# A graph layer on one core: a ring of eight gathered row tiles, the root product in two halves, and nine of these products kept for later

## What was changed

The ring `rows` has eight slots (the upper four lie where `wy` lay); `highs`, `sel` and the copies of the sums keep four. The root product z is cut in two halves of two matmuls, and one segment sum is put behind each half. Of the 79 products 3 run ahead of the first sum, 67 are spread over 79 blocks of two sums, and 9 run after the last sum: two ahead of the mending matmuls, seven behind. In the layers after the first z goes to two other PSUM tiles. The split of the next Wl is divided: two passes ahead of the mending addition, two after it, one after the last z. Wr is loaded from ScalarE's queue.

```diff
+FIRST, LATE = 3, 9
+RING = 8
...
-        rows = sb("rows", [P, 4, D])
+        rows = sb("rows", [P, RING, D])
+        wy_at = rows_at + 16 * D
...
+        def psZ(l, s):
+            return (psY[s] if l == 0 else (psH, psM)[s])[:, :]
...
+        def sum_blocks():
+            due = FIRST
+            for b in range(NT):
+                upto = FIRST + (b + 1) * (NT - FIRST - LATE) // NT
+                nodes = [(t // 2, t % 2) for t in range(due, upto)]
+                due = upto
+                yield nodes, [(t // 4, t % 4) for t in (2 * b, 2 * b + 1) if t < ET]
+
+        def late_nodes():
+            return [(t // 2, t % 2) for t in range(NT - LATE, NT)]
...
             def gather_edge(i, c, l):
                 t, g, n = at(i, c, 4)
-                used = l * uses(g) + n
-                pool.wait_ge(seg_ps[g], used)
-                pool.indirect_dma_start(out=rows[:, g, :], out_offset=None, in_=y_d,
+                if t >= RING:
+                    pool.wait_ge(seg_ps[g], l * uses(g) + n + 1 - RING // 4)
+                pool.indirect_dma_start(out=rows[:, t % RING, :], out_offset=None, in_=y_d,
...
# TensorE, each layer
-                for node, edges in edge_blocks(pe):
+                for t in range(1, FIRST):
+                    z_product(t // 2, t % 2, l)
+                for nodes, edges in sum_blocks():
+                    for half, e in enumerate(edges):
+                        for node in nodes:
+                            z_half(*node, l, half)
+                        segment_sum(*e, l)
+                    if len(edges) == 1:
+                        for node in nodes:
+                            z_half(*node, l, 1)
+
+                late = late_nodes()
+                for node in late[:2]:
                     z_product(*node, l)
-                    for e in edges:
-                        segment_sum(*e, l)
-
...
                     mm.then_inc(mend_ps, 1)
+                for node in late[2:]:
+                    z_product(*node, l)
...
# ScalarE, each block
+                for nodes, edges in sum_blocks():
+                    ahead = two_on(edges)
+                    for k, e in enumerate(edges):
+                        for a in ahead[k:k + 1]:
+                            high(*a, l)
                         take_sums(*e, l)
-                    for e in two_on(edges)[2:]:
-                        high(*e, l)
                     for e in edges:
                         store_sums(*e, l)
...
# VectorE, each layer
+                late = late_nodes()
+                take_z(*late[0], l)
                 if l + 1 < LAYERS:
-                    split_w(l)
+                    split_high(l)
+                take_z(*late[1], l)
                 for b, r in BLOCKS:
...
                     dve.tensor_tensor(rows[0:r, g, :], rows[0:r, g, :], psS[b][0:r, :], ALU.add)\
                        .then_inc(mend_add, 1)
+                take_z(*late[2], l)
+                if l + 1 < LAYERS:
+                    split_cross()
+                for node in late[3:]:
+                    take_z(*node, l)
+                if l + 1 < LAYERS:
+                    split_low(l)
                 all_turns(dve, z_sb, l + 1)
```

More of the change, by code:

```diff
@@ L80, in build @@
         res = sb("res", [P, NT, D])
-        wy_at = nc.sbuf_base
-        wy = sb("wy", [P, C, D])
         wz_at = nc.sbuf_base
@@ L129, in build @@
         avec = nc.alloc_sbuf_tensor_at("avec", [P, D], F32, offset=hw_at + 12 * D)
+        wy = nc.alloc_sbuf_tensor_at("wy", [P, C, D], F32, offset=wy_at)
         w_high = nc.alloc_sbuf_tensor_at("w_high", [P, C, D], F32R, offset=wy_at)
         w_low = nc.alloc_sbuf_tensor_at("w_low", [P, C, D], F32R, offset=wz_at)
+        w_part = nc.alloc_sbuf_tensor_at("w_part", [P, C, D], F32R, offset=outs_at)
         w_cross = nc.alloc_sbuf_tensor_at("w_cross", [P, C, D], F32R, offset=hw_at)
@@ L137, in build @@
         x_cross = nc.alloc_sbuf_tensor_at("x_cross", [P, 2, D], F32R, offset=outs_at + 8 * D)
-        lows = nc.alloc_sbuf_tensor_at("lows", [P, 4, D], F32R, offset=rows_at)
+        lows = nc.alloc_sbuf_tensor_at("lows", [P, RING, D], F32R, offset=rows_at)
         sel = nc.alloc_sbuf_tensor_at("sel", [P, 4, P], F32R, offset=hTs_at)
@@ L182, in build @@
         acol_in = sem("acol_in")
-        parts_set = sem("parts_set")
+        high_parts = sem("high_parts")
+        low_parts = sem("low_parts")
         xh_set = sem("xh_set")
@@ L222, in build @@
         oh_used = sems("oh_used", 4)
-        edge_in = sems("edge_in", 4)
+        edge_in = sems("edge_in", RING)
         hi_set = sems("hi_set", 4)
@@ L308, in edge_blocks, with landed @@
             yield (PAIRS, 0), [(PAIRS - 1, 2), (PAIRS - 1, 3), (PAIRS, 0)]
+        def landed(t, l):
+            slot = t % RING
+            return 16 * (l * len(range(slot, ET, RING)) + t // RING + 1)
+        def sum_blocks():
[7 more added lines that the diff above has]
+            return [(t // 2, t % 2) for t in range(NT - LATE, NT)]
         START_SLOT = (1, 0)
@@ L391, in _ @@
                     sp.dma_start(rows[0:r, START_SLOT[b], :], starts_d[b * P:b * P + r]).then_inc(mend_in[b], 16)
+                for g in range(4):
+                    sp.wait_ge(seg_ps[g], (l + 1) * uses(g))
                 if l + 1 < LAYERS:
@@ L395, in _ @@
                 else:
-                    for g in range(4):
-                        sp.wait_ge(seg_ps[g], LAYERS * uses(g))
+                    for e in range(X):
+                        sp.dma_start(wy[:, :, e * F:(e + 1) * F], W1[e].rearrange("(c p) f -> p c f", p=P))\
+                          .then_inc(wy_in, 16)
                     load_row(avec, al[l], avec_in)
@@ L400, in _ @@
                     sp.dma_start(b2s[:, :].bitcast(F32), b2_d).then_inc(b2_back, 16)
-                    for e in range(X):
-                        sp.dma_start(wy[:, :, e * F:(e + 1) * F], W1[e].rearrange("(c p) f -> p c f", p=P))\
-                          .then_inc(wy_in, 16)
                 if l + 1 == LAYERS:
@@ L409, in _ @@
                 if l + 1 < LAYERS:
[L410 to L419, removed]
+                    each_pair(sp, lambda i, c: store_y(i, c, l + 1), True)
                 else:
@@ L490, in gather_edge @@
                 t, g, n = at(i, c, 4)
-                used = l * uses(g) + n
-                pool.wait_ge(seg_ps[g], used)
-                pool.indirect_dma_start(out=rows[:, g, :], out_offset=None, in_=y_d,
+                if t >= RING:
+                    pool.wait_ge(seg_ps[g], l * uses(g) + n + 1 - RING // 4)
+                pool.indirect_dma_start(out=rows[:, t % RING, :], out_offset=None, in_=y_d,
                                         in_offset=bass.IndirectOffsetOnAxis(ap=col(srcT, t), axis=0),
-                                        bounds_check=NT * P - 1).then_inc(edge_in[g], 16)
+                                        bounds_check=NT * P - 1).then_inc(edge_in[t % RING], 16)
             def gather_node(i, c, l, read=xn_ready):
@@ L650, in dense @@
                 x_transpose(0, 1, k)
-                pe.wait_ge(parts_set, k)
+                pe.wait_ge(high_parts, k)
                 def tile(i, c):
@@ L660, in tile @@
                         y_cross(i, c - 1, k)
+                    if first:
+                        pe.wait_ge(low_parts, k)
                     y_low(i, c, k)
@@ L686, in z_product, with z_half @@
                 pe.wait_ge(z_sb[s], l * uses(s) + n)
-                kept_product(psY[s][:, :], t, wz, z_ps[s])
+                kept_product(psZ(l, s), t, wz, z_ps[s])
+            def z_half(i, c, l, half):
+                t, s, n = at(i, c, 2)
+                if half == 0:
+                    pe.wait_ge(z_sb[s], l * uses(s) + n)
+                for q in (2 * half, 2 * half + 1):
+                    mm = pe.matmul(psZ(l, s), part(t, q), wz[:, q, :], start=(q == 0), stop=(q == C - 1))
+                if half == 1:
+                    mm.then_inc(z_ps[s], 1)
             def segment_sum(i, c, l):
@@ L697, in segment_sum @@
                 pe.matmul(psS[g % 2][:, :], sel[:, g, :], highs[:, g, :], start=True, stop=False)
-                pe.matmul(psS[g % 2][:, :], sel[:, g, :], lows[:, g, :], start=False, stop=True)\
+                pe.matmul(psS[g % 2][:, :], sel[:, g, :], lows[:, t % RING, :], start=False, stop=True)\
                   .then_inc(seg_ps[g], 1)
@@ L707, in _ @@
                     dense(l)
-                all_turns(pe, y_sb, l + 1)
+                if l == 0:
+                    all_turns(pe, y_sb, l + 1)
                 pe.wait_ge(wz_in, 16 * (l + 1))
@@ L829, in high @@
                 t, g, n = at(i, c, 4)
-                act.wait_ge(edge_in[g], 16 * (l * uses(g) + n + 1))
-                copy(highs[:, g, :], rows[:, g, :], hi_set[g])
+                act.wait_ge(edge_in[t % RING], landed(t, l))
+                act.wait_ge(seg_ps[g], l * uses(g) + n)
+                copy(highs[:, g, :], rows[:, t % RING, :], hi_set[g])
```

(59 more changed lines are left out.)

## What the kernel has to compute

```python
# x: 10000 x 512 float32; src, dst: 20000 edges (two directions of 5000, and 10000 loops), sorted by dst
def _sage_layer(x, src, dst, Wl, bl, Wr, a):
    n = x.shape[0]
    msg = x[src]
    agg = jax.ops.segment_sum(msg, dst, num_segments=n)
    deg = jax.ops.segment_sum(jnp.ones((src.shape[0],), x.dtype), dst, num_segments=n)
    agg = agg / jnp.maximum(deg, 1.0)[:, None]
    out = agg @ Wl + bl + x @ Wr
    return jnp.where(out >= 0, out, a * out)
...
x = x + gnn(layernorm(x))      # three sage layers, 512 -> 512
x = x + moe(layernorm(x))      # 8 experts, the best 2 weighted
```

## Where the time went without the edit

| what | before |
|---|---|
| median of 3 runs | 2796.14 us |
| profiled execution: its time, its span | 2793.8 us, 2792.2 us |
| TensorE (PE) busy | 2638.6 us, 95% |
| VectorE (DVE) busy | 1809.3 us, 65% |
| ScalarE (ACT) busy | 1255.3 us, 45% |
| z and first layer's y, L585, x1896 | 858.2 us busy, idle before 12.6 us |
| first matmul of a sum, L697, x471 | 259.9 us busy, idle before 22.1 us |
| second matmul of a sum, L698, x471 | 185.6 us busy, idle before 0.0 us |
| high part, ACT L802 highs<-rows, x471 | 295.0 us busy, mean 629 ns |
| sum out of PSUM, ACT L802 outs<-psS, x471 | 251.2 us busy, mean 584 ns |
| transposes of the next stage, PE L559, x1264 | 200.3 us busy, idle before 84.6 us |
| gather of edge rows: issue to landing | 3.7 us median |
| chain that ended last | PE 86%, DMA 7%, issue 3%, DVE 2% |

### Profiler output for the unedited kernel

The page is one execution under the profiler, slowest core; times in us unless marked ns, Lnnn a source line. Parts: engine busy times, 40 slices in busy tenths (PEclk is TensorE's granted clock), DMA queues, the critical chain, the costliest instruction groups (busy, mean ns, idle before and its releaser), DMA issues.

```text
span 2792.2 us, 41830 instructions
## 1 busy us (share of the span) xinstructions
PE 2638.6 (95%) x9195; PEld 1503.4 (54%) x9195; DVE 1809.3 (65%) x5090; ACT 1255.3 (45%) x2681; POOL 1016.4 (36%) x1054
## 2 busy tenths in 40 slices
PE   7999999999599999999499999999869999999999
PEld 3444454554388854454288865544435555555554
DVE  5555555555599945555499965555457777777775
ACT  2223244455388844545288865444412222222222
POOL 2222244444344434544333324444422222222221
PEclk9999999999699999999799999999979999999999
DMA  4343377777355557777445547777732222222221
GB/s 135 129 135 130 116 219 233 233 237 241 102 166 164 164 181 234 239 237 234 146 153 164 166 152 240 238 231 234 224 103 82 87 83 86 84 85 86 83 87 49
DMA packets 200919, 446.37 MB, mean 160 GB/s; under 512 B 34383, under 2 KB 34695, under 8 KB 200836
## 3 DMA queue, kind: packets, MB, share of 16 engines
q0 software_dynamic: 64928, 207.55, 27.1%
q10 hardware_dynamic: 67824, 123.50, 11.9%
q1 hardware_dynamic: 68084, 114.16, 11.7%
HBM read 238.50 MB, written 207.11 MB: 160 GB/s over the span
## 4 chain that ended last, share of the span: by engine, by line
PE 86%; DMA 7%; issue 3%; DVE 2%; POOL 1%; ACT 1%; SPq 0%; ACTq 0%; POOLq 0%; DVEq 0%
PE psY L585 33%; PE psY L565 10%; PE psH L565 10%; PE psT L559 5%; PE psY L599 5%; PE psY L607 5%; PE psY L616 5%; DMA rows<-y_rows,lists 4%; PE psS L697 4%; PE psS L698 3%; PE psM L565 2%; PE psS L559 1%; PE psH L769 1%; POOL rows L493 1%; DMA wy<-in_L_gnn_Wl 1%
## 5 line engine op out<-in xcount | busy, mean ns | idle before, releaser
L585 PE MATMUL psY<-wz,res 128*128 128x512 f32 x1896 | 858.2, 596 | 12.6 <-ACT outs L802 12.6
L493 POOL DMA_INDIRECT rows<-y_rows,lists x471 | 515.2, 1094 | 594.1 <-PE psS L698 442.3
L1141 DVE TENSOR_TENSOR lows<-rows,highs 128x512 fp32r<-128x512 f32 x471 | 326.8, 694 | 485.7 <-ACT highs L802 484.8
L585 PEld LDWEIGHTS psY<-wz,res 128*128 128x128 f32 x1896 | 361.5, 191 | 378.6 <-issue 344.9
L802 ACT ACTIVATE highs<-rows 128x512 fp32r<-128x512 f32 x471 | 295.0, 629 | 550.1 <-DMA rows<-y_rows,lists 536.6
L500 POOL DMA_INDIRECT rows<-sum_rows,nodeI x237 | 293.3, 1238 | 318.5 <-DVE rows L1149 280.4
L474 POOL TENSOR_TENSOR st<-st,small 128x1 f32<-128x1 f32 x158 | 90.0, 570 | 652.8 <-DVE st L1041 652.8
L585 PE MATMUL psY<-wy,res 128*128 128x512 f32 x632 | 285.5, 595 | 0.7 <-ACT res L802 0.7
L565 PE MATMUL psY<-wy,xTs 128*128 128x512 f32 x632 | 286.0, 596 | 0.0
L565 PE MATMUL psH<-wz,hTs 128*128 128x512 f32 x632 | 284.2, 593 | 0.7 <-ACT hTs L802 0.7
L697 PE MATMUL psS<-highs,sel 128*128 128x512 f32 x471 | 259.9, 552 | 22.1 <-ACT outs L802 12.0
(11 more groups left out here) (154 smaller groups left out, 3465.7 us busy)
## 6 DMA issues: line engine op xcount, KB each, us to landing
sum_rows<-outs ACTq DMA_DIRECT2D x471, 256.0 KB, 3.5
y_rows<-outs SPq DMA_DIRECT2D x237, 256.0 KB, 2.0
rows<-in_x POOLq DMA_DIRECT2D x78, 256.0 KB, 2.9
outs<-in_x SPq DMA_DIRECT2D x78, 256.0 KB, 2.6
out_rows<-res SPq DMA_DIRECT2D x78, 256.0 KB, 2.1
rows<-y_rows,lists POOLq DMA_INDIRECT x471, 3.7
rows<-sum_rows,nodeI POOLq DMA_INDIRECT x237, 3.5
wy<-in_L_gnn_Wl SPq DMA_DIRECT2D x3, 1024.0 KB, 7.4
```

The costliest lines, as they stand in the source:

```text
L493: pool.indirect_dma_start(out=rows[:, g, :], out_offset=None, in_=y_d, in_offset=bass.IndirectOffsetOnAxis(ap=col(srcT, t), axis=0), bound ...
L585: mm = pe.matmul(dest, part(t, c), w[:, c, :], start=(c == 0), stop=(c == C - 1))
L1141: dve.tensor_tensor(lows[:, g, :], rows[:, g, :], highs[:, g, :].bitcast(F32), ALU.subtract)\
```

## Expected

TensorE was taken to set the time. Per layer, 32 us less edge stage minus 6 us more stretch gains 26 us, 78 over three layers: 2796 - 78 = 2718 us, between 2686 and 2762.

## Timing with the edit

The kernel now needs 3.6% less time.

| what | before | after |
|---|---|---|
| median | 2796.13 us (4 runs) | 2694.32 us (4 runs, 2692.97 to 2695.04) |
| ratio to before, 95% interval | | 0.9639, 0.9618 to 0.9659 |
| profiled execution: its time, its span | 2793.8 us, 2792.2 us | 2695.0 us, 2693.4 us |

The kernel is 102 us faster; the two profiled spans differ by 98.8 us.

What follows compares the result with a forecast made beforehand.

Steps and rivals of the forecast that it cites:

- TensorE bounds the edge stage and stands still for some 40 us behind it: Edge stage: TensorE busy 351 of 362 us, then nearly nothing for 41 us while the sums are mended, in three layers.
- nine products are 32 us of TensorE's work: Edge stage: a z product takes about 3.5 us; nine kept back take some 32 us out, 362 to 330 us.
- I let the two cancel: Edge stage: idle time shrinking with eight slots and halves was set against ScalarE holding TensorE up at twelve blocks without product.
- The 11 us: TensorE's idle time in the edge stage, expected to shrink with eight slots and a sum behind each half.
- the stretch grows from 41 to 47 us: Behind the last sum: addition some 6 us earlier, but VectorE takes products between; first transposed tile's input at 40, not 34 us.
- predicted near 37: Stretch behind the edge stage: TensorE waits for PSUM twice, so the ninth kept-back product ends near 37 us.
- the last layer is alike: The last layer's stretch behind the edge stage was taken to grow like the others, from 41 to about 47 us.
- The way to the other side: Gathers and stores, DMA share 0.75, set the edge stage's pace: it stays 362 us, kernel 2814 us; chance of slower 0.04.
- 3 x 26: Gain per layer: 32 us out of the edge stage less 6 us longer stretch, 26 us; over three layers 78 us.

## Review

### Why the prediction was right in its time and wrong in where it comes from

The prediction was 2718 us, between 2686 and 2762; measured are 2694.32, after 2796.13. The main cause of the gain is the edge stage, which fell by 38 us in each of three layers (358.1 to 320.1 us), for 6.2 us more in the dead stretch behind its last sum. Of the 38 us, 25.7 are the nine products (z = x*Wr) that left the stage, and 12.3 went without any product leaving, 7.2 of them with the eight slots for gathered rows (with four, halves and no late product the stage took 353.0 us, with eight 345.8). These slots decide whether the gain is there: with them, and a sum behind each half product, TensorE no longer waits for gathered rows where a pair of sums has no product beside it. The changed kernel with four slots alone took 2792.72 us (0.9972 of before), with no product kept back 2739.32 us (0.9782), as it stands 0.9639: the late products are 40 of the 102 us. With four slots keeping them back didn't gain but cost 0.9% (0.9884 without, 0.9972 with).

- That TensorE bounds the edge stage and stands still for some 40 us behind it was right: its idle time fell from 153.6 to 64.1 us, and that is 89.5 of the 98.8 us between the two spans. The other 9.3 us are matmuls that took less time, in step with the clock: the stretch of the second layer stood at a granted clock of 0.52 and is now at 0.94.
- That nine products are 32 us of TensorE's work was right (9 x 3.43 = 31 us). The step that failed is "I let the two cancel". It set 11 us of idle time, which ring and halves would shrink, against pairs of sums without a product, in which ScalarE would hold TensorE up. They don't cancel. Without late products the stage fell by 12.3 us, from 358.1 to 345.8. Keeping nine back then took it to 320.1, 25.7 less, so the pairs without a product gave back only some 5 of the 31 us: TensorE stood idle for ScalarE by at most 0.2 us at a time, 7.3 us in the whole execution. That is 38 us a layer instead of 32, 18 us over three layers. The 11 us were misread, too: 6.3 of them stand ahead of the stage's first product, where neither ring nor halves reach, and some of the time lost within the stage doesn't show as idle time. That 11 comes near the 12.3 us gained is luck.
- The larger error is one of attribution. The sum put the whole gain on the products and none on the ring. With everything but the late products the kernel already gained 61 us, some two thirds of it in the edge stages and most of the rest in stretches that the divided weight split seems to have shortened; with late products but four slots and whole products it lost 63 us (2864.52 against 2801.51 on that chip, 1.0232). The prediction priced the product's departure, not what its 3.43 us had been hiding: with four slots, a round of 7.7 us from one sum of a slot to the next, of which 5.41 us was the gather. At the pace of 2.18 us a sum, four slots just cover it; a pair without a product doesn't, and leaves waits of 2.7 us and then 7 us at a granted clock of 0.58.
- That the stretch grows from 41 to 47 us was right in size: 39.7 to 45.9 in the mean, 41.0 to 45.6 in the second layer, where the ninth product ended 36.7 us after the last sum, predicted near 37. It hides two things, though. Without late products it was 35.0 us, shorter by 7 in the two layers with the divided weight split, and the nine products put 10.9 on that, as VectorE takes their results before it makes the next inputs. That the last layer is alike missed: there is no split to divide there, and its stretch grew by 8.8 us, from 36.0 to 44.8.
- The turn from the dense stage into the edge stage had no term of its own: it fell from 6.3 to 4.1 us in the second layer and to 3.8 in the third, since the first product no longer waits for ScalarE's copies of y.
- The way to the other side, gathers and stores setting the pace, was named for the wrong reason. It was put on a DMA share of 0.75; the share rose to 0.81 with eight slots and TensorE didn't wait for it. With four slots the stage did stay long, 352.7 us at a share of 0.77: what ran out was slots, not bandwidth.

The Trainium skill's page "TensorE: Matmul & The Clock Gate" (What's actually happening) says that the array's clock has a throttled level of half the full rate, to which an idle engine falls. The trace agrees on the level: half a product took 3.41 us at a granted clock of 0.58 and 1.72 us at 1.00. It fell there after two short waits with a sum between them.

Summed up: 78 us were predicted as 3 x 26; 18 more came from the stage, 4 from the turns, less 1 in the stretches, which makes 99, the difference of the two profiled spans. Three parts of the change were in every run and weren't measured alone: the divided weight split, the PSUM tiles of z with the other load of Wr, and the three products ahead of the sums. Eight slots with whole products and none kept back weren't run either. ScalarE's new order seems to cost with four slots (with four slots, whole products and none kept back the stage took 369.4 us, after 358.1 before), which isn't settled.

### What to carry to other kernels

Work that is moved off a busy stage to fill a hole elsewhere may have been hiding the latency of that stage's transfers: compare the round of one buffer (free, issue, landing, conversions) with the number of buffers times the new pace, at the places with least work and not in the mean. Deepen the ring in the same change. A short wait of the matmul engine can cost a second time, by the clock: with four slots, 63 us more of waits came with 31 us more of busy time.

### What the runs showed of the hardware

The granted clock fell after waits as short as 2.10 and 0.56 us with one sum between them, in the run with four slots; in total TensorE was busy 31 us longer there, mostly by the clock, beside 63 us more of idle time. It doesn't fall after every such wait: in the same run a single wait of 2.27 us at 1144 us was followed by a granted clock of 1.00, and in the run with four slots and whole products so were waits of 1.16 and 1.42 us around 1151 to 1153 us. What tells these apart isn't shown.
